# Product-key experts on two dense and two gathered token tiles per stage, in plain fp32

### Which function is being tuned?

```python
def ffn(x):                       # x: layernorm of the state, 512 tokens a core, D = 512
    q1, q2 = split(x @ Wq)        # 4 heads, 64 + 64 columns each
    sim1, sim2 = q1 @ keys1.T, q2 @ keys2.T          # 128 keys a side
    s1, i1 = top_k(sim1, 8); s2, i2 = top_k(sim2, 8)
    scores, at = top_k(s1[:, None] + s2[None, :], 8)  # of the 64 sums
    idx = take(i1 * 128 + i2, at)                     # 32 picks a token
    idx = where(idx >= E, E - 1, idx)                 # E = 4096 experts: JAX clamps
    h = silu(x . e_down[idx]) * relu(scores)
    return sum(h * e_up[idx])

x = x + 0.5 * ffn(layernorm(x))
x = x + branch(layernorm(x))      # rank-64 butterfly state, and D_vec * u
x = x + 0.5 * ffn(layernorm(x))
```

### What does the change do?

Two tiles are dense in a stage and two are gathered, and the two that are gathered in the first stage are dense in the second. All matmuls take plain fp32 operands, one matmul in place of three, so the high and low parts, their storage and the remainders kept in DRAM are gone, and the weights land directly in 8 buffers of two blocks each. There are 16 gate batches in place of 24 over both stages, and 132 gathered rows in place of 66. A part of the gathered rows, every second in the down blocks and every third after them, is scaled by ScalarE and added by GpSimd to the residual tile; VectorE adds the others in PSUM. The products of the gate values move from VectorE to GpSimd. The norm, the branch and the searches of the tiles move into the blocks of the neighbouring stage, and the factor 0.5 moves into the scores. The core of the diff:

```diff
+TILES = [(0, 1, 2, 3), (2, 3, 0, 1)]
+ND = 2
+DT = ND * P
+SEARCH = [(0, 2, 3, 1), (2, 3, 0, 1)]
...
+DUOS = STEPS // 2
+NWP = 8
+NROW = 10
+NTMP = 4
...
+GATES_AT = [[2, 3, 5, 6, 9, 11, 12, 13], [0, 2, 3, 5, 7, 9, 10, 12]]
+DVE_GATES_FROM = 12
+SEARCH_AT = [{3: (4, 5, 5, 6), 1: (11, 12, 13, 14)}, {3: (0, 0, 1, 2), 0: (3, 4, 5, 6), 1: (11, 13, 13, 14)}]
+GROUPS = [[0, 0, 6, 2, 0, 0, 4, 1, 7, 1, 2, 1, 1, 1, 5, 0], [0, 0, 0, 0, 0, 0, 1, 6, 0, 5, 0, 3, 0, 3, 3, 2]]
+FETCH_AT = [1, 8]
+LAG = 1
+POOL_ADDS = [(2, 3), (2, 3)]
...
+def pool_adds(s, k):
+    if k < sum(GROUPS[s]):
+        return k % POOL_ADDS[s][0] == 1
+    return k % POOL_ADDS[s][1] == 0 and k < 56
...
-        w = sb("w", [P, NW, 2, D], F32R)
-        raw = sb("raw", [P, NR, 2, D])
-        hs = sb("hs", [P, NH, 2, DT], F32R)
-        xT = sb("xT", [P, 2, KC, TOK], F32R)
-        wq = sb("wq", [P, 2, 2, KC, PAIR], F32R)
-        keys = sb("keys", [P, 2, HEADS, 2 * NK], F32R)
+        w = sb("w", [P, NWP, 2, D])
+        rows = sb("rows", [P, NROW, 2 * D])
...
+                if p >= NWP:
+                    sp.wait_ge(used, p - NWP + 1)
+                sp.dma_start(w[:, p % NWP, :, :], weights_d[p % STEPS].rearrange("p (j d) -> p j d", j=2)).then_inc(w_in[p % NWP], 16)
...
-            def weights_low(n):
-                pool.wait_ge(w_high, n + 1)
-                if NW <= n < STEPS + NW:
-                    pool.wait_ge(*kept(n - NW))
-                slot = w[:, n % NW, :, :]
-                pool.tensor_tensor(slot[:, L, :], raw[:, n // 2 % NR, n % 2, :], slot[:, H, :].bitcast(F32),
-                                   ALU.subtract).then_inc(split_pool, 1)
-            def hidden_low(s, u):
-                pool.wait_ge(hid_high, s * STEPS + u + 1)
-                slot = hs[:, u % NH, :, :]
-                pool.tensor_tensor(slot[:, L, :], hid[:, u, :], slot[:, H, :].bitcast(F32), ALU.subtract).then_inc(hid_low_pool, 1)
...
+            def row_add(s, k):
+                if not pool_adds(s, k):
+                    return
+                n = s * ALL_PICKS + k
+                t = TILES[s][k // PICKS]
+                pool.wait_ge(scaled, rows_scaled(n))
+                if rows_scaled(n) > 1:
+                    pool.wait_ge(added_pool, rows_scaled(n) - 1)
+                pool.tensor_tensor(xres[:, t, :], xres[:, t, :], rows[:, n % NROW, D:2 * D], ALU.add).then_inc(added_pool, 1)
...
-                act.wait_ge(merge_c, merged(s, 0, MERGE))
+                if j == 0:
+                    act.wait_ge(merge_c, merged(s, g))
                 act.wait_ge(pick_silu, n + 1)
-                act.activation(hval[:, 2, k:k + 1], hval[:, 1, k:k + 1], ACT.Copy, scale=share[:, k:k + 1]).then_inc(weighted, 1)
+                act.activation(hval[:, 2, k:k + 1], hval[:, 1, k:k + 1], ACT.Copy, scale=share[:, g, j:j + 1]).then_inc(weighted, 1)
+                if pool_adds(s, k):
+                    act.wait_ge(weighted, n + 1)
+                    row = rows[:, n % NROW, D:2 * D]
+                    act.activation(row, row, ACT.Copy, scale=hval[:, 2, k:k + 1]).then_inc(scaled, 1)
...
             def project(s, k):
-                n = s * PICKS + k
+                n = s * ALL_PICKS + k
+                g, j = divmod(k, PICKS)
                 dve.wait_ge(gathered[n % NROW], 16 * (n // NROW + 1))
-                down_row = rows[:, n % NROW, 0:D]
-                if k == DOWN_PICKS:
-                    dve.wait_ge(xs_up, s + 1)
-                xs_row = xs0[:] if k < DOWN_PICKS else xs_p
-                dve.scalar_tensor_tensor(out=down_row, in0=down_row, scalar=1.0, in1=xs_row, op0=ALU.mult, op1=ALU.mult,
-                                         accum_out=hval[:, 0, k:k + 1]).then_inc(projected, 1)
+                if j == 0:
+                    dve.wait_ge(xs_up, 2 * s + g + 1)
+                if n >= 2:
+                    dve.wait_ge(projected, n - 1)
+                dve.scalar_tensor_tensor(out=products[:, n % 2, :], in0=rows[:, n % NROW, 0:D], scalar=1.0, in1=K[:, X_BANK[g], :],
+                                         op0=ALU.mult, op1=ALU.mult, accum_out=hval[:, 0, k:k + 1]).then_inc(projected, 1)
             def add(s, k):
-                n = s * PICKS + k
+                if pool_adds(s, k):
+                    return
+                n = s * ALL_PICKS + k
+                g = k // PICKS
+                row, total = rows[:, n % NROW, D:2 * D], K[:, SUM_BANK[g], :]
                 dve.wait_ge(weighted, n + 1)
-                up_row = rows[:, n % NROW, D:2 * D]
-                if k == 0:
-                    dve.tensor_scalar(acc[:], up_row, hval[:, 2, k:k + 1], None, ALU.mult).then_inc(added, 1)
+                if k == first_of_dve(s, g):
+                    dve.tensor_scalar(total, row, hval[:, 2, k:k + 1], None, ALU.mult).then_inc(added_dve, 1)
                 else:
-                    dve.wait_ge(added, n)
-                    if k == DOWN_PICKS:
-                        dve.wait_ge(silu_done, (s + 1) * STEPS)
-                    sum_in = acc[:] if k <= DOWN_PICKS else acc_p
-                    sum_out = acc[:] if k < DOWN_PICKS else acc_p
-                    dve.scalar_tensor_tensor(out=sum_out, in0=up_row, scalar=hval[:, 2, k:k + 1], in1=sum_in,
-                                             op0=ALU.mult, op1=ALU.add).then_inc(added, 1)
+                    dve.wait_ge(added_dve, row_added(n)[1] - 1)
+                    dve.scalar_tensor_tensor(out=total, in0=row, scalar=hval[:, 2, k:k + 1], in1=total,
+                                             op0=ALU.mult, op1=ALU.add).then_inc(added_dve, 1)
...
+                for k in range(DOWN_PICKS[s], ALL_PICKS + LAG):
+                    if k < ALL_PICKS:
+                        project(s, k)
+                    if k >= DOWN_PICKS[s] + LAG:
+                        add(s, k - LAG)
...
+            take_dense(1, 0)
+            take_dense(1, 1)
+            take_gathered(1, 3)
...
-            def three(out, lhs, rhs, first, last):
-                for k, (a, b) in enumerate(((H, H), (H, L), (L, H))):
-                    ins = pe.matmul(out, lhs(a), rhs(b), start=first and k == 0, stop=last and k == 2)
-                return ins
...
             def down(s, i):
-                n = s * ITEMS + i
-                pe.wait_ge(*low_done(n))
-                if s:
-                    pe.wait_ge(w_high, n + 1)
-                if i >= 4:
-                    pe.wait_ge(silu_done, s * STEPS + i - 3)
-                else:
-                    pe.wait_ge(q_low, (s + 1) * QUERIES)
-                for c in range(KC):
-                    ins = three(B[:, i % 4, 0:DT], lambda a: w[:, n % NW, a, c * P:c * P + P],
-                                lambda b: xT[:, b, c, P:], c == 0, c == KC - 1)
+                duo_w = weights_at(s * STEPS + i)
+                if i >= 2:
+                    pe.wait_ge(silu_done, s * DUOS + i - 1)
+                for b in range(2):
+                    for c in range(KC):
+                        ins = pe.matmul(down_out(i)[:, b, :], duo_w[:, b, c * P:c * P + P], xT[:, c, DT:], start=c == 0, stop=c == KC - 1)
                 ins.then_inc(used, 1)
             def up(s, u, d):
-                n = s * ITEMS + STEPS + u
-                if d == 0:
-                    pe.wait_ge(*low_done(n))
-                    if s:
-                        pe.wait_ge(w_high, n + 1)
-                    pe.wait_ge(*hidden_low_done(s, u))
-                ins = three(O[:, d, :], lambda a: hs[:, u % NH, a, d * P:d * P + P],
-                            lambda b: w[:, n % NW, b, :], u == 0, u == STEPS - 1)
-                if d == ND - 1:
+                duo_w = weights_at(s * STEPS + DUOS + u // 2)
+                if gated_first(s, u // 2):
+                    pe.wait_ge(*gated(s, u // 2))
+                ins = pe.matmul(K[:, OUT_BANK[d], :], hid[:, u, d * P:d * P + P], duo_w[:, u % 2, :], start=u == 0, stop=u == STEPS - 1)
+                if d == ND - 1 and u % 2:
                     ins.then_inc(used, 1)
                 elif u == STEPS - 1:
                     ins.then_inc(out_done, 1)
```

More of the change, by code:

```diff
@@ new lines, in row_added, with rows_scaled, all_added @@
+        def row_added(n):
+            s, k = divmod(n, ALL_PICKS)
+            by_pool = [pool_adds(*divmod(m, ALL_PICKS)) for m in range(n + 1)]
+            if pool_adds(s, k):
+                return added_pool, sum(by_pool)
+            return added_dve, n + 1 - sum(by_pool)
+        def rows_scaled(n):
+            return row_added(n)[1]
+        def all_added(s, g):
+            last = s * ALL_PICKS + g * PICKS + PICKS
+            by_pool = sum(pool_adds(*divmod(m, ALL_PICKS)) for m in range(last))
+            return last - by_pool, by_pool
@@ L461, in _ @@
+            rstd(0, "ffn", 2)
+            rstd(0, "ffn", 3)
+            pool.wait_ge(applied, 3)
+            pool.memset(rows[:, 8:, :], 0.0).then_inc(const_c, 1)
             pool.iota(iota1[:], pattern=[[1, STEPS]], base=0, channel_multiplier=0,
```

(246 more changed lines are left out.)

946 lines of the change are left out of this document (336 added, 610 removed).

### What did one profiled run look like?

One profiled execution on the slowest core, in us unless ns is written; L12 is line 12 of the kernel. 1 busy time (PEld: TensorE's weight loads), 2 busy tenths in 40 slices (PEclk: granted clock), 3 DMA queues, 4 the chain that ended last, 5 costly groups with the idle time before them and its releaser, 6 DMA issues.

```text
span 447.3 us, 8563 instructions; the slowest of 8 cores (437.5 to 447.3 us)
## 1 busy us (share of the span) xinstructions
PE 389.0 (87%) x2173; PEld 345.1 (77%) x2173; DVE 355.3 (79%) x840; ACT 228.4 (51%) x573; POOL 245.7 (55%) x244
## 2 busy tenths in 40 slices
PE   5798739879898979899869999799999996989887
PEld 5798639879888857667757889799999994767765
DVE  2699946998476989999874589848756598899995
ACT  2333327557646555656622313567776655565561
POOL 3827996486855679889521100001415155989872
PEclk9899959989998999999989999989999999999999
DMA  7407554576444435455360122715544432434542
GB/s 187 135 1 202 177 151 132 134 221 215 126 155 124 130 117 153 147 166 189 132 228 8 48 96 73 249 58 188 194 153 144 151 114 96 128 123 138 171 148 95
DMA packets 30065, 62.59 MB, mean 140 GB/s; under 512 B 9707, under 2 KB 10347, under 8 KB 30016
## 3 DMA queue, kind: packets, MB, share of 16 engines
q1 hardware_dynamic: 20512, 54.05, 37.8%
q0 software_dynamic: 9504, 7.98, 6.7%
HBM read 79.21 MB, written 9.44 MB: 198 GB/s over the span
## 4 chain that ended last, share of the span: by engine, by line
PE 39%; DVE 17%; issue 15%; DMA 12%; ACT 8%; POOL 7%; DVEq 0%; ACTq 0%; SPq 0%; POOLq 0%
PE B L988 22%; PE O L1036 8%; DMA rows<-experts,idx 6%; PE O L988 5%; DMA raw<-weights 4%; DVE w L866 4%; DVE rows L820 3%; DVE B L836 3%; ACT w L505 3%; POOL hs L392 3%; ACT hot L543 3%; DMA hid<-query_weights 2%; POOL w L385 2%; DVE gated L802 1%; PE O L1100 1%
## 5 line engine op out<-in xcount | busy, mean ns | idle before, releaser
L988 PE MATMUL O<-w,hs 128*128 128x512 f32 x576 | 138.8, 395 | 16.7 <-POOL hs L392 9.3
L988 PEld LDWEIGHTS O<-w,hs 128*128 128x128 f32 x576 | 105.6, 188 | 48.6 <-issue 27.4
L988 PE MATMUL B<-xT,w 128*128 128x384 f32 x768 | 141.2, 340 | 0.0
L988 PEld LDWEIGHTS B<-xT,w 128*128 128x128 f32 x768 | 133.9, 190 | 0.1
L406 POOL DMA_INDIRECT rows<-experts,idx x64 | 79.3, 1239 | 60.2 <-DVE share L766 37.2
L505 ACT CAST w<-raw 128x512 fp32r<-128x512 f32 x128 | 78.3, 616 | 26.2 <-DMA raw<-weights 17.9
L385 POOL TENSOR_TENSOR w<-raw,w 128x512 fp32r<-128x512 f32 x36 | 49.2, 1378 | 49.8 <-ACT w L505 49.4
L1036 PE MATMUL O<-hot 128*128 128x128 f32 x384 | 53.8, 300 | 22.9 <-ACT hot L543 19.1
L1036 PEld LDWEIGHTS O<-hot 128*128 128x128 f32 x384 | 51.0, 212 | 26.8 <-issue 26.8
L392 POOL TENSOR_TENSOR hs<-hid,hs 128x384 fp32r<-128x384 f32 x56 | 59.7, 1069 | 14.2 <-ACT hs L582 13.0
L866 DVE TENSOR_TENSOR w<-raw,w 128x512 fp32r<-128x512 f32 x60 | 60.6, 1011 | 2.5 <-ACT w L505 2.5
(11 more groups left out here) (99 smaller groups left out, 407.4 us busy)
## 6 DMA issues: line engine op xcount, KB each, us to landing
raw<-weights SPq DMA_DIRECT2D x64, 512.0 KB
lows<-w SPq DMA_DIRECT2D x16, 512.0 KB, 5.2
w<-lows SPq DMA_DIRECT2D x16, 512.0 KB, 5.3
xres<-x SPq DMA_DIRECT2D x4, 256.0 KB, 5.6
hid<-query_weights SPq DMA_DIRECT2D x2, 512.0 KB, 7.8
rows<-last_expert POOLq DMA_DIRECT2D x2, 512.0 KB
rows<-experts,idx POOLq DMA_INDIRECT x64
y<-xres SPq DMA_DIRECT2D x4, 256.0 KB, 2.1
```

The source lines that it names most:

```text
L988: ins = pe.matmul(out, lhs(a), rhs(b), start=first and k == 0, stop=last and k == 2)
```

### How fast was the old version?

| quantity | value |
|---|---|
| device time, median of 3 | 446.13 us |
| profiled execution, slowest core, span | 447.3 us |
| spans of the 8 cores | 437.5 to 447.3 us |
| mean granted TensorE clock, by core | 0.969 to 0.980 |
| TensorE matmul busy | 389.0 us (87%) |
| TensorE weight load busy | 345.1 us (77%) |
| VectorE busy | 355.3 us (79%) |
| ScalarE busy | 228.4 us (51%) |
| GpSimd busy | 245.7 us (55%) |
| HBM read, written | 79.21 MB, 9.44 MB |

### What happened to the run time?

Faster: a run takes 3.5% less time than it did.

The changed kernel takes 429.92 us (median of 4 runs, 429.4 to 431.89) against 446.01 us before: a ratio of 0.9646, 95% interval 0.9613 to 0.968. It is 16 us faster, and it missed the forecast of 402 us by 28.

A forecast was written before the change was run, and what follows sets the result against it. The prediction took the kernel before as bound by TensorE and operand splitting, and no engine after as bound over 345 us. Lead-in 44, first stage 165 to 180 and second 170 to 180 gave about 400; forecast 402 us, range 382 to 425.

The forecast's parts named there:

- the hidden turn: Between the stages: searches and branch, now inside the blocks, shorten the lead-in and the turn; no size of its own.
- Down blocks 114 us, up blocks 114 us: TensorE's dense blocks: down from 133 to 114 us (256 matmuls of 256 columns), up from 134 to 114 (128 of 512).
- near 345 at most: TensorE busy time over the whole kernel: falls from 389 to near 345 us at most.
- two pieces of the chain: Prices of dense matmuls before: 24 of 384 columns in 4.16 us, 173 ns each; 54 of 512 in 12.52, 232 each.
- VectorE about 305 to 330 us: VectorE busy time: 355 us becomes 305 to 330, losing remainders and slow adds, gaining dot products and adds.
- GpSimd about 290 us: GpSimd busy time: 246 becomes about 290 us, losing remainders, gaining 64 gathers at 1239 ns and 46 adds, 63 us.
- By stage 44 us lead-in, 165 to 180 for the first stage, 170 to 180 for the second: Whole kernel by stage, limited in turns by VectorE, GpSimd and TensorE: about 400 us.
- It ends slower if three engines wait for one another, about 460 us: Rival: engines near 300 us each wait in fixed lists, TensorE idle about 130 us instead of 58; slower, chance 0.04.
- the likeliest case: Whole kernel: faster by over 2%, chance 0.90, with 402 us predicted.

### Why was the forecast wrong?

Main cause of the gain: the turn between the stages is hidden. Before, TensorE had 40.5 us between its last up block of the first stage and the next down block, filled by the norm, the rank-64 branch and the searches of four tiles, one behind the other; after, 3.1 us. With that work of the first stage's two gathered tiles put back behind the rows, and all else of the change kept, the kernel took 451.8 us, against 429.9 with it hidden and 446 before: without the hiding there is no gain. The forecast named the hidden turn, but only as a shortening, with no term of its own.

Main cause of the shortfall: the gathered rows, paced by GpSimd. The second stage's last tile can be gathered only when the merge of its search is done, at 338 us. GpSimd's fixed list had rows of the other tile ahead of it, so its first transfer came at 355.3 us, 17 us later, and that list takes 1.89 us a row where every third row's add stands in it. Its 33 rows x 1.89 are 62 us, and the last gather ended at 418.8, while TensorE was done at 401; the last landing, the last sums and the store took the 9 us to 428.1. With 30 of the last 33 rows left out the kernel took 407.2 us, so these rows are 22.7 of the 28 us that were missing. With only the late adds of the second stage moved from GpSimd to VectorE it took 422.5 us, and the cores 4 to 7 ended at 406 to 411 us in place of 422 to 424. What kept the cores 0 to 3 at 417 to 420 us in that run is open; over the whole kernel VectorE stood idle there for 22 to 35 us with nothing that the profile shows to wait for, and for 0.6 us on the cores 4 to 7.

Step by step:

- "Down blocks 114 us, up blocks 114 us": the count of columns was right, the clock was not. The lines of the trace that it was priced from were at a granted clock of 1.00 (2.4 GHz), and the first stage ran at 0.81 (1.95 GHz, between the two levels of 1.2 and 2.4), so the 16 records of a pair of down blocks took 4.20 us and not 3.46. Busy times were 129.6 and 123.8 us. TensorE came to 357.7 us for "near 345 at most". That sum took off 267 us for the dense blocks of the kernel before, by two pieces of the chain; their groups were busy 280 us (141.2 and 138.8). With 280 it gives 331 us at full clock, and with the 25 us that the dense groups took over 228 it gives 356.
- The Trainium skill, "TensorE: Matmul & The Clock Gate", section "Seeing it yourself", states a limit of peak current that takes a die to 13/16 of 2.4 GHz, 1.95 GHz, when several of its cores run dense matmuls. The trace agrees with the level, 0.81 in most of the stretch from 20 to 175 us; no run here changed the number of cores. By that rule alone the two dense groups would take 228 x 16/13 = 281 us, an estimate; they took 253 us, since the clock was back at 1.00 in most of the second stage; the measured time decides.
- The clock did not make the miss. With half of the first stage's dense products left out, the kernel took 429.8 us, the same as with them, so slower matmuls in that stage fell into time that TensorE would have waited in. With half of the second stage's left out it took 425.3 us, 4.7 us less, which bounds what the clock can have cost there.
- "VectorE about 305 to 330 us": 296.7. "GpSimd about 290 us": the terms given for it add up to 279 us, and it was busy for 252.7, chiefly as a gather took 1021 ns and not 1239; but 0.30 us follow each gather in a row of them and 0.78 us each add, which no busy time shows. These 0.30 us sum to 27.5 us over the kernel.
- "By stage 44 us lead-in, 165 to 180 for the first stage, 170 to 180 for the second": this is the step that failed. Counted to the first gate batch the lead-in was 46.6 us, the first stage took 185 us to the end of its last up block, at 231.3, and the second 194 us from its first down block to the end, 14 to 24 more than forecast. Each stage was priced by the busy time of its engines, as if rows could be spread over the whole of it. The rows of a tile start only behind its search and behind the rows ahead of them in GpSimd's list, and the last 33, 62 us of that list, began when TensorE had 45 us left. The first stage, 5 to 20 us over its forecast, was held by the same list: with all of GpSimd's adds moved to VectorE the second stage began at 220 to 223 us on cores 4 to 7, in place of 229 to 231, and these cores ended at 390 to 394 us in place of 422 to 424. The kernel as a whole took 434.4 us then, by the cores 0 to 3, for a cause that stays open.
- "It ends slower if three engines wait for one another, about 460 us": it did not, with 70 us idle on TensorE (428.1 - 357.7). But a part of the mechanism named there ate the expected gain: VectorE waited for rows that stood late in GpSimd's fixed list, while TensorE had finished; the forecast gave it a chance of 4% as a whole, and no part of the likeliest case.

### What carries over to other kernels?

Price a stage by its latest dependency as well: take the moment at which the last stream of work does start in its engine's list, which may be later than its data are ready (355 and 338 us here), and add its items times the pace of the slowest list that they pass, gaps between instructions included. Before giving a helper engine a share of the arithmetic, see whether it also issues the transfers that feed the receiver: here each add on GpSimd delayed the next gathers, and VectorE, which was to be relieved, stood idle for 17.9 us on one core. And halve the work of the busiest engine once: TensorE was 96% busy over most of the first stage, and half of its dense work there cost nothing.

### What did the runs show of the hardware?

A gather of 128 rows of 4 KB occupies GpSimd for 0.99 to 1.0 us, and behind another gather the next one starts 0.27 to 0.30 us later, with nothing waited for that the profile shows, 1.26 to 1.30 us apart. In the kernel before, the mean was 1239 ns.

A VectorE instruction on 32 elements a partition, 0.34 us on core 7, lasted 6.83 us on core 0, until GpSimd had ended five element-wise instructions back to back. In order of time, the kernel after, core 0, VectorE:

```profile
323.04 6.83 DVE L693 TENSOR_SCALAR j<-pos 128x32 uint32<-128x32 uint32 x1
```

and GpSimd:

```profile
323.69 1.28 POOL L366 TENSOR_TENSOR xres<-xres,rows 128x512 f32<-128x512 f32 x1
324.91 4.92 POOL L416 TENSOR_TENSOR hid<-hid,tmp 128x512 f32<-128x512 f32 x4
329.98 1.03 POOL L380 DMA_INDIRECT rows<-experts,idx  x1 [0.16 <-issue]
```

VectorE's instruction ends at 329.87 us, between GpSimd's last multiply (329.83) and its next gather; it starts 0.65 us ahead of the first of the five. On core 7 it came 1.9 us into the gathers behind them and took 0.34 us. Seven of the eight cores show 4.8 to 6.8 us at this place, ahead of the merge that lets the last tile's rows start. The Trainium skill, "GPSIMD Engine Reference", section "8. Key points", says that GpSimd shares its SBUF interfaces with VectorE, and names contention with VectorE's two-port modes and with instructions of two SBUF inputs. The trace agrees in that a VectorE instruction ended only with GpSimd's element-wise work; it has one SBUF input, and no run here shows whether it ran in a two-port mode. Core 7, where it was not held, had a span of 422.3 us beside 422.5 to 423.2 of cores 4 to 6, so the hold can have cost little; what moving GpSimd's multiplies away would give was not tried.

VectorE stood idle with nothing that the profile shows to wait for during 7.9 to 19.0 us on the cores 0 to 3 of the changed kernel, 0.6 to 0.9 us on the cores 4 to 7, and at most 0.3 us on any core of the kernel before. The granted clocks of the two groups of cores are alike (0.863 to 0.876 and 0.864 to 0.877). The cause is open.
